# Two copies move from VectorE to ScalarE, and the interleaved stages of attention and of the chain behind it are set to other places

## What was changed

The rounding of the gated product (`acts`, high part) goes from VectorE to ScalarE, and so does the copy of V into `vaug` for all sequences but the first. In `IN_ATT` the product `down` goes from half-step 8 to 9, `rroot` from 16 to 15, `scale` and `affine` from 18 to 19, `qk0` from 21 to 23, `qksplit0` from 22 to 23, `qk1` from 23 to 25 and `qksplit1` from 25 to 29. In `MID` the V products stand partly ahead of `outp0`, `back_sum` ahead of `before0`, and `before3` and `before4` ahead of `gate0`. The first five fillers hold 1, 2, 1, 2, 1 maxima instead of 2, 2, 1, 1, 1.

```diff
-        FIRST_SOME = (2, 2, 1, 1, 1)
+        FIRST_SOME = (1, 2, 1, 2, 1)
...
-        IN_ATT = {4: ["moved", "xT"], 5: ["xcopy"], 6: ["xsplit"], 8: ["down"], 9: ["relu"], 11: ["up"], 12: ["resid"],
-                  13: ["squares"], 15: ["sum"], 16: ["rroot"], 17: ["rows"], 18: ["scale", "affine"], 19: ["split"],
-                  21: ["qk0"], 22: ["qksplit0"], 23: ["qk1"], 25: ["qksplit1"]}
+        IN_ATT = {4: ['moved', 'xT'], 5: ['xcopy'], 6: ['xsplit'], 9: ['down', 'relu'], 11: ['up'], 12: ['resid'], 13: ['squares'], 15: ['sum', 'rroot'], 17: ['rows'], 19: ['scale', 'affine', 'split'], 23: ['qk0', 'qksplit0'], 25: ['qk1'], 29: ['qksplit1']}
...
-        MID = ["bank_left", "uturn3", "outp0", "unorm3", "va0", "va1", "va2", "va3", "outp1", "vcopy0", "vcopy1", "xtwo", "before0",
-               "back_sum", "before1", "back_rows", "before2", "back_low", "gate0", "before3", "hid0", "before4"]
+        MID = ['uturn3', 'bank_left', 'unorm3', 'va0', 'outp0', 'va1', 'va2', 'va3', 'vcopy0', 'outp1', 'vcopy1', 'xtwo', 'back_sum', 'before0', 'before1', 'back_rows', 'before2', 'before3', 'back_low', 'before4', 'gate0', 'hid0']
...
                 def s_hid(b, f):                       # ScalarE
+                    sc.wait_ge(act_ready, FC * b + f + 1)
+                    if f >= 2:
+                        sc.wait_ge(outc_done, (FC - 1) * b + f - 1)
+                    nc.scalar.copy(acts[:, 0, f % 2, :], act[:, f % 2, :]).then_inc(act_hi, 1)
                     if f == 1:
...
+                def s_vcopy(f, first, i):              # ScalarE
+                    if first:
+                        return
+                    sc.wait_ge(v_ready, 2 * f + i + 1)
+                    nc.scalar.copy(vaug[:, 2 * i:2 * i + 2, :, 0:DH],
+                                   ps[:, 4 + i, :].rearrange("p (t h d) -> p t h d", t=2, h=NH)).then_inc(v_copied, 1)
...
                 def s_vcopy(f, first, i):              # VectorE
+                    if not first:
+                        return
                     dve.wait_ge(v_ready, 2 * f + i + 1)
...
                     nc.vector.tensor_tensor(act[:, f % 2, :], ps[:, 5, :], sg[:], ALU.mult).then_inc(act_ready, 1)
-                    dve.wait_ge(act_ready, FC * b + f + 1)
-                    nc.vector.tensor_copy(acts[:, 0, f % 2, :], act[:, f % 2, :]).then_inc(act_hi, 1)
```

More of the change, by code:

```diff
@@ L894, in step @@
                             at_half(2 * s + j // 2)
-                front = {"late": s_late, "xcopy": s_xcopy, "qksplit": s_qksplit, "relu": s_relu, "squares": lambda f, first: squares(xn, xr, x1_ready, f, x1_sq),
+                front = {"late": s_late, "xcopy": s_xcopy, "qksplit": s_qksplit, "relu": s_relu, "vcopy": s_vcopy,
+                         "squares": lambda f, first: squares(xn, xr, x1_ready, f, x1_sq),
                          "step": lambda f, first, s: step(f, s), "scores": lambda f, first, s: step(f, s)}
```

## The computation

```python
def adapter(x, h, ...):                                   # per sequence its own weights
    dWd = ((h @ Wdd.T + bdd) * 0.1).reshape(B, 128, 256)
    dWu = ((h @ Wdu.T + bdu) * 0.1).reshape(B, 256, 128)
    down = relu(einsum('bld,bnd->bln', x, Wd + dWd) + bd)
    return x + einsum('bln,bdn->bld', down, Wu + dWu) + bu

def ada_rmsnorm(x, t, gamma_w, beta_w):
    return (t @ gamma_w.T)[:, None] * (x * rsqrt(mean(x * x, -1) + 1e-6)) + (t @ beta_w.T)[:, None]

def attention(x, W_q, W_k, W_v, W_o):                     # 16 heads, scale 0.25
    q, k, v = split(x @ W_q.T), split(x @ W_k.T), split(x @ W_v.T)
    return join(softmax(0.25 * q @ k.T) @ v) @ W_o.T

x = adapter(x, cond)
x = x + (t @ attn_alpha_w.T)[:, None] * attention(ada_rmsnorm(x, ...), ...)
y = ada_rmsnorm(x, ...)
return x + (t @ ffn_alpha_w.T)[:, None] * (silu(y @ gate_w.T) * (y @ hidden_w.T) @ out_w.T + out_b)
```

## Where the time went without the edit

| | |
|---|---|
| time, median of 3 runs | 594.3 us (593.67 to 594.84) |
| profiled execution, its own time | 595.91 us |
| its span | 593.8 us |
| mean granted TensorE clock | 0.916 of full |
| TensorE busy | 513.6 us (86%) |
| VectorE busy | 359.5 us (61%) |
| ScalarE busy | 245.5 us (41%) |
| GpSimd busy | 122.6 us (21%) |

### One profiled run, no edit

The page is one execution under the profiler, slowest core; times in us unless marked ns, Lnnn a source line. Parts: engine busy times, 40 slices in busy tenths (PEclk is TensorE's granted clock), DMA queues, the critical chain, the costliest instruction groups (busy, mean ns, idle before and its releaser), DMA issues.

```text
span 593.8 us, 6810 instructions
## 1 busy us (share of the span) xinstructions
PE 513.6 (86%) x2535; PEld 282.2 (48%) x2535; DVE 359.5 (61%) x632; ACT 245.5 (41%) x438; POOL 122.6 (21%) x112
## 2 busy tenths in 40 slices
PE   5899568489989879999898799998988998896896
PEld 4566346211334457743344577432445773223784
DVE  1445545387675657777756677777656777833322
ACT  2455525212565432146653311567523115693311
POOL 0221542330122002241210122323101220000131
PEclk9999858665899969999999799999996999999799
DMA  9998533950013850010138400100393001000001
GB/s 279 364 407 269 168 119 112 239 128 2 1 38 106 231 106 1 1 37 1 51 111 216 104 0 2 36 2 1 124 241 62 1 2 36 2 1 1 1 1 35
DMA packets 43456, 53.95 MB, mean 91 GB/s; under 512 B 5856, under 2 KB 40416, under 8 KB 41504
## 3 DMA queue, kind: packets, MB, share of 16 engines
q1 hardware_dynamic: 42768, 52.61, 29.9%
q0 software_dynamic: 576, 0.79, 0.6%
q10 hardware_dynamic: 80, 0.13, 0.1%
HBM read 37.62 MB, written 15.73 MB: 90 GB/s over the span
## 4 chain that ended last, share of the span: by engine, by line
PE 66%; DVE 12%; DMA 8%; ACT 6%; issue 3%; POOL 2%; SPq 1%; POOLq 0%; DVEq 0%; ACTq 0%
PE ps L739 11%; PE ps L689 9%; PE ps L662 9%; DVE negmax L1052 7%; PE ps L679 6%; PE ps L744 5%; ACT probs L844 5%; PE ps L721 5%; PE ps L517 3%; PE ps L629 3%; PE ps L725 2%; DMA dw_scr<-dw_out 2%; PE ps L643 2%; PE ps L710 2%; DMA kst<-qk_scr 1%
## 5 line engine op out<-in xcount | busy, mean ns | idle before, releaser
L1052 DVE TENSOR_REDUCE negmax<-ps 128x1 f32<-128x512 f32 x256 | 163.3, 684 | 64.9 <-PE ps L662 63.6
L844 ACT ACTIVATE probs<-ps 128x512 f32<-128x512 f32 x256 | 136.7, 601 | 104.7 <-PE ps L679 104.2
L662 PE MATMUL ps<-kst,qst 96*128 96x512 bf16 x256 | 100.3, 425 | 20.9 <-DVE negmax L1052 10.2
L679 PE MATMUL ps<-qst,kst 98*128 98x512 bf16 x256 | 87.8, 393 | 3.1 <-ACT probs L844 3.1
L689 PE MATMUL ps<-probs,vaug 128*32 128x512 f32 x512 | 69.9, 619 | 4.5 <-ACT probs L844 3.4
L1257 POOL TENSOR_TENSOR acts<-act,acts 128x512 fp32r<-128x512 f32 x32 | 41.0, 1282 | 129.3 <-DVE acts L1131 129.3
L850 ACT ACTIVATE sg<-ps 128x512 f32<-128x512 f32 x32 | 19.1, 597 | 112.9 <-PE ps L744 112.9
L662 PEld LDWEIGHTS ps<-kst,qst 96*128 96x128 bf16 x256 | 22.7, 102 | 79.8 <-DVE negmax L1052 53.0
L679 PEld LDWEIGHTS ps<-qst,kst 98*128 98x128 bf16 x256 | 22.2, 100 | 69.7 <-ACT probs L844 50.0
L739 PE MATMUL ps<-ys,gw 128*128 128x512 f32 x128 | 42.6, 458 | 5.4 <-ACT ys L836 5.4
L517 PE MATMUL ps<-ident,dd_in 128*128 128x128 f32 x256 | 35.1, 295 | 7.9 <-DMA dd_in<-in_L_cond_Wdd 6.1
(11 more groups left out here) (150 smaller groups left out, 650.2 us busy)
## 6 DMA issues: line engine op xcount, KB each, us to landing
dd_in<-in_L_cond_Wdu SPq DMA_DIRECT2D x8, 1024.0 KB, 7.9
dd_in<-in_L_cond_Wdd SPq DMA_DIRECT2D x7, 1024.0 KB, 8.4
qst<-qk_scr SPq DMA_DIRECT2D x8, 768.0 KB, 6.0
kst<-qk_scr SPq DMA_DIRECT2D x8, 768.0 KB, 8.9
qk_scr<-qs SPq DMA_DIRECT2D x8, 384.0 KB, 5.1
qk_scr<-ks SPq DMA_DIRECT2D x8, 384.0 KB, 5.5
xnat<-in_x SPq DMA_DIRECT2D x4, 512.0 KB, 7.2
qk_scr<-qs SPq DMA_DIRECT2D x8, 256.0 KB, 5.3
```

What stands on the lines that cost most here:

```text
L662: pe.matmul(ps[:, bank, :], qst[0:KMAX, h, t * P:(t + 1) * P], kst[0:KMAX, h, :], start=True, stop=True).then_inc(max_ready, 1)
L679: pe.matmul(ps[:, score_bank(b, t), :], kst[0:KALL, 4 * g + j, kt * P:(kt + 1) * P], qst[0:KALL, 4 * g + j, :], start=True, stop=True).the ...
L844: nc.scalar.activation(probs[:, s % NPR, j, :], ps[:, score_bank(b, t), :], ACT.Exp, scale=SCALE).then_inc(exp_done, 1)
L1052: nc.vector.tensor_reduce(negmax[:, h, t:t + 1], ps[:, bank, :], AX_X, ALU.max, negate=True).then_inc(max_read, 1)
```

## Expected

The prediction took TensorE to bound the kernel nearly everywhere, with waits inside two latency chains on the path. Root, copies and chain summed to 594.3 - 4.2 - 0.3 + 1.8 = 591.6 us, range 588.3 to 595.4.

## Measured

Change in run time: -0.69%.

The changed kernel takes 588.99 us (median of 20 runs) and the kernel before 593.39 us (20 runs beside it): the ratio is 0.9931, with a 95% interval of 0.9916 to 0.9945, so 4.1 us are gained by the ratio (3.3 to 5.0) and 4.4 by the medians. The forecast was 2.7 us.

What follows compares the result with a forecast made beforehand.

Steps and rivals of the forecast that it cites:

- The root of the front: Next front, in attention: reciprocal root one half-step earlier ends a 1.44 us TensorE wait, about 4.2 us gained.
- the later q and k: Attention: q and k one step later delay their stacks about 2.5 us, which the later need covers.
- The rest is even: The moves not priced separately, `down` one half-step later among them, neither gain nor lose.
- The copies: Feed-forward roundings and V copies off VectorE: 0.3 us gained in all, the V copies giving nothing.
- The chain behind attention: Between attention and feed-forward: gate0 begins near 335.3, not 333.87; 0.6 us lost on each of three sequences, 1.8 us.
- The square sums: Between attention and feed-forward: already waited for behind the first fillers (1.49 us), so putting them first gains nothing.

## Afterwards

### Why the prediction was right, and which of its steps were not

**The outcome and its cause.** 4.4 us faster by medians, where 2.7 were forecast: 589.0 us for 591.6, of which 0.9 us is that the kernel before took 593.4 us in twenty runs and 594.3 in the three that the forecast started from. The main cause is the new places of the next sequence's front within attention: with them alone the kernel took 586.2 us for 592.3, and attention that carries a front fell from 53.68 to 51.37 us in the second sequence and by as much in the third. In the first, two profiles that met the same clock give 59.22 us with the old front and 56.99 with the new one. Together that is 6.9 us. A part is lost again behind attention, and the copies give nothing.

**The root of the front: right place, wrong account of what brings it.** The forecast was that the reciprocal root, one half-step earlier, would by itself end a wait of 1.44 us and be worth 4.2 us. The wait did end: the step fell from 4.06 to 2.56 us. But with the root alone moved, the kernel took 591.6 us for 592.3, a difference within its interval, since TensorE then reached q 1.5 us sooner and stood for GpSimd's low part of the normed x, and that step grew from 4.76 to 6.15 us. The low part came no sooner, as VectorE scaled x at the same moment as before (31.04 us after the first value products, for 31.05): there its work waits for the attention output and not for the root. The forecast took the later q and k for neutral and weighed only their stacks. In truth they are the other half of this gain: with the root earlier and q and k two half-steps later, but `down` where it was, the kernel took 589.0 us for 593.3 and attention 52.13 us for 53.68. The size, 4.2 us, was met by the pair (3 x 1.55 = 4.65 us in the profile), not by the step that was credited with it; that it came out near is luck. Later q and k alone were not tried.

**"The rest is even": missed.** The adapter's `down` product one half-step later was taken for neutral; it gives 0.76 us per sequence. These rows of the timeline of the kernel before show why:

```profile
276.05 1.06 PE L689 MATMUL ps<-probs,vaug 128*32 128x512 f32 x8
277.04 1.19 PE L580 MATMUL ps<-xs,wa 128*128 128x512 f32 x4
278.07 0.63 PE L584 MATMUL ps<-xs,wa 128*128 128x512 f32 x2
278.54 0.39 PE L679 MATMUL ps<-qst,kst 98*128 98x512 bf16 x1
...
278.97 1.08 ACT L844 ACTIVATE probs<-ps 128x512 f32<-128x512 f32 x2 [2.50 <-PE ps L679]
```

and these of the kernel after, what stands in their place:

```profile
272.60 1.06 PE L686 MATMUL ps<-probs,vaug 128*32 128x512 f32 x8
273.59 0.39 PE L676 MATMUL ps<-qst,kst 98*128 98x512 bf16 x1
...
274.02 1.09 ACT L841 ACTIVATE probs<-ps 128x512 f32<-128x512 f32 x2 [1.00 <-PE ps L676]
...
274.29 1.28 PE L577 MATMUL ps<-xs,wa 128*128 128x512 f32 x4
```

The value products and `down` stood back to back, with no score from 276.05 to 278.54, and ScalarE ran dry for 2.50 us. With two scores set between them it waits 1.00 us there and 0.95 us behind `down`. The Trainium skill, PSUM — Partial Sum Buffer, "Engine vs sequencer instructions", says that matmuls start and complete in program order and that the other engines' queues are strict FIFO; the rows agree, as a score due at 277.04 starts at 278.54.

**The copies: right.** They were said to be worth 0.3 us, as TensorE bounds the feed-forward and the V copies lay in a shadow. Alone on ScalarE they gave 592.0 us for 592.3; the full change without them took 588.5 us and with them 588.6. From one chunk's gate products to the next, TensorE takes 5.05 us before (343.57 to 348.62) and 5.06 after (338.22 to 343.28).

**The chain behind attention: mechanism right, size open.** The forecast said that three maxima ahead of the low part of y would start gate0 1.4 us later, that fewer fillers behind it would win most of that back, and that 1.8 us would be lost in all, mostly by the clock. gate0 starts 1.19 us later in the second sequence (1.3 in the first, 2.1 in the third), and in the second the next gate products 0.79 us later (20.75 us after attention for 19.96). The square sums gained nothing by standing first, as forecast: they start 9.43 us after attention in both kernels. Inside the change the list costs about 1.8 us by medians (588.6 us with the new list, 586.8 with the old one) and 1.0 where both are without the copies, with overlapping intervals, so the size of 1.8 is not shown to be right. With the old front the same list cost 6.9 us (599.2 for 592.3). The three stretches from one attention to the next together took, in single profiles, 189.9 to 191.9 us with the old front and the old list (three profiles, one of them with the root moved, which gave 190.6, and one with the copies), 197.2 with the new list alone, 191.6 to 193.3 with the new front and the old list (three, one of them with `down` kept and one with the copies), and 193.0 to 194.4 with front and list both new (three). The feed-forward chunks were as fast with the list alone; the difference lies where the clock fell. What sets the moment of the fall was not tried, so why the old front meets it worse stays open.

**Put together.** In attention 4.65 us by root with q and k, and 2.3 by `down`, are 6.9 us. Behind attention the new front gives back 1.7 us and the new list 1.5, by the means of those profiles. This leaves 3.7 us, against 4.4 measured (3.3 to 5.0 by the ratio's interval). The forecast's 2.7 us came out too small mainly for lack of `down`'s share, and near the measured time partly by luck: it lacked that gain and also what the new front costs behind attention. Not in this sum are some 3 us by which the first attention was shorter still in most kernels with the new front, where the clock rose sooner; whether the new front brings that is not shown.

### What to carry to other kernels

A stage that waits in one engine's program can be helped by being asked for later as well as by being made earlier, and where a chain runs over several engines both can be needed, as here (0.10 us per sequence for the earlier root alone, 1.55 with q and k later): after moving one link, look for the next link in the same chain, or the wait only changes its name. Where two products stand back to back in TensorE's program ahead of the tile that another engine lives on, set that tile between them. A profile of one run prices a reordering at full clock; what it costs around a fall of the granted clock has to be timed, and timed together with the other parts of the change (6.9 us for the list alone, 1 to 1.8 within the change).

### What the runs showed of the hardware that was not expected

The granted clock, which goes between 2.4 and 1.2 GHz (1.00 and 0.50 in the windows), falls in the norm's chain at a place that differs from kernel to kernel. In the second sequence it fell behind the square sums in the kernel before and about where they begin with the new list alone: the same sixteen products take 1.95 and 3.29 us. TensorE had then been busy 4.51 and 4.07 of 6.00 us in that chain, and it was back at the full clock in the course of the first feed-forward products.

In that sequence the time from attention to attention repeats: 62.6 to 62.9 us in three profiles with the old front and list (one with the root moved, one with the copies), 63.9 to 64.1 in three with the new front and the old list, 63.0 in three with both new, 65.8 in the one with the new list alone. In the first and third sequences profiles of the same groups differ by up to 1.7 us. Not all of it is the clock: the kernel before took 62.6 us in the second sequence and 65.3 in the third, and length times the share of clock missing is 3.4 and 5.2 us, so about 1 of these 2.7 us has another cause.

At the start of the first attention the clock was low in all ten profiles. Its mean over that attention was 0.98 in five of the six with the new front, where it rose early, and 0.90 to 0.93 in the sixth and in the four with the old front; the early rise goes with about 3 us less (53.97 us for 56.99). The moved stages stand only behind this rise, so nothing seen here makes it theirs.

The Trainium skill, TensorE: Matmul & The Clock Gate, "What's actually happening", says that the gate's window of activity is free-running. That fits a rise and a fall whose place shifts from kernel to kernel, as above; the second sequence repeated to 0.4 us, and no run here shows the window.
